# Norms of element i + 2 taken at the end of element i of the first pass, loops written out, setup led by x

**Trace summary.** One profiled execution on the slowest core, in us unless ns is written; L12 is line 12 of the kernel. 1 busy time (PEld: TensorE's weight loads), 2 busy tenths in 40 slices (PEclk: granted clock), 3 DMA queues, 4 the chain that ended last, 5 costly groups with the idle time before them and its releaser, 6 DMA issues.

```text
span 5011.3 us, 148164 instructions
## 1 busy us (share of the span) xinstructions
PE 3768.8 (75%) x64161; PEld 3022.3 (60%) x64161; DVE 2636.5 (53%) x6136; ACT 1350.5 (27%) x1909; POOL 1298.3 (26%) x1400
## 2 busy tenths in 40 slices
PE   1777777777777776857888888888888888889960
PEld 0555455545455554546777777777877777776630
DVE  5555554555555554225566566666666665663322
ACT  0333323332323332322222222222222222223310
POOL 2222222222222222442221222112221222102237
PEclk9898989898999988978998999999999989999985
DMA  2233333333333321533223333332223333303433
GB/s 45 59 71 67 66 66 67 65 70 67 61 63 61 61 59 41 158 113 75 50 53 66 66 66 61 62 62 60 49 47 59 66 66 63 61 20 121 129 107 101
DMA packets 262165, 347.07 MB, mean 69 GB/s; under 512 B 51832, under 2 KB 225880, under 8 KB 256864
## 3 DMA queue, kind: packets, MB, share of 16 engines
q1 hardware_dynamic: 223968, 250.64, 25.0%
q0 software_dynamic: 31424, 85.75, 5.6%
q10 hardware_dynamic: 6144, 1.06, 0.1%
HBM read 185.35 MB, written 150.91 MB: 67 GB/s over the span
## 4 chain that ended last, share of the span: by engine, by line
PE 50%; DVE 23%; issue 15%; DMA 5%; POOL 3%; ACT 3%; ACTq 1%; SPq 1%; DVEq 0%; POOLq 0%
PE ps L1910 5%; PE ps L1879 5%; DVE cm L1383 4%; DVE mcol L1379 4%; PE ps L1875 4%; PE ps L1901 3%; PE ps L1888 3%; PE ps L1894 3%; PE ps L1816 3%; DMA q_stack<-cpart 2%; POOL probs L773 2%; PE ps L1619 2%; PE ps L1576 2%; DVE negmax L1256 2%; PE ps L1999 2%
## 5 line engine op out<-in xcount | busy, mean ns | idle before, releaser
L920 ACT ACTIVATE probs<-ps 128x1024 f32<-128x1024 f32 x512 | 524.7, 1025 | 1565.8 <-PE ps L1901 1554.3
L1879 PE MATMUL ps<-q_stack,rel_stack 128*128 128x32 bf16 x16384 | 829.6, 193 | 67.2 <-issue 67.2
L1879 PEld LDWEIGHTS ps<-q_stack,rel_stack 128*128 128x128 bf16 x16384 | 629.7, 101 | 68.3 <-issue 68.3
L1379 DVE TENSOR_REDUCE mcol<-ps 128x256 f32<-128x1024 f32 x512 | 627.0, 1225 | 62.1 <-PE ps L1879 40.0
L1208 DVE TENSOR_REDUCE negmax<-ps 128x1 f32<-128x384 f32 (+6 forms) x528 | 415.1, 801 | 270.9 <-PE ps L1578 267.1
L1576 PE MATMUL ps<-k_stack,q_stack 128*128 128x128 bf16 (+3 forms) x1024 | 307.2, 358 | 187.2 <-DVE negmax L1208 114.2
L1383 DVE TENSOR_REDUCE cm<-ps 128x2 f32<-128x256 f32 x512 | 216.8, 424 | 418.1 <-PE ps L1888 416.5
L1875 PE MATMUL ps<-k_stack,probs 128*128 128x32 bf16 x8192 | 370.0, 178 | 56.6 <-DMA k_stack<-scr_rel_q 40.1
L832 ACT ACTIVATE probs<-ps 128x512 f32<-128x512 f32 (+2 forms) x512 | 339.1, 701 | 252.7 <-PE ps L1621 250.8
L1875 PE MATMUL ps<-k_stack,o_raw_win 128*128 128x32 bf16 x8192 | 371.4, 178 | 47.5 <-issue 38.6
L1875 PEld LDWEIGHTS ps<-k_stack,probs 128*128 128x128 bf16 x8192 | 333.2, 98 | 81.2 <-issue 64.6
(11 more groups left out here) (309 smaller groups left out, 7014.9 us busy)
## 6 DMA issues: line engine op xcount, KB each, us to landing
yd<-probs SPq DMA_DIRECT2D x78, 256.0 KB, 2.2
scr_mla_q<-q_plain SPq DMA_DIRECT2D x96, 128.0 KB, 2.4
scr_mla_k<-k_parts SPq DMA_DIRECT2D x96, 128.0 KB, 2.4
q_stack<-scr_mla_q SPq DMA_DIRECT2D x16, 768.0 KB
k_stack<-scr_mla_k SPq DMA_DIRECT2D x16, 768.0 KB
scr_win_q<-q_plain SPq DMA_DIRECT2D x96, 128.0 KB, 2.4
scr_win_k<-k_parts SPq DMA_DIRECT2D x96, 128.0 KB, 2.4
q_stack<-scr_win_q SPq DMA_DIRECT2D x16, 768.0 KB
```

What stands on the lines that cost most here:

```text
L920: nc.scalar.activation(pr[:, :, :, l:l + LB], PS[:, b:b + 2, :].rearrange("p b (k h l) -> p (b k) h l", k=2, h=H), ACT.Exp).then_inc(s_ex[ ...
L1379: v.tensor_reduce(mcol[:, t % 2], src, AX.X, ALU.max).then_inc(s_rm, 1)
L1879: last = mm(out[:, :, 2 * u:2 * u + 2], rel_stack[:, c:c + P], qe[:, :, l0 + 2 * u:l0 + 2 * u + 2], start=False, stop=True, skip_group_che ...
```

**Starting point.**

| what | value |
|---|---|
| median of 3 runs (lowest, highest) | 5015.34 us (5011.96, 5028.63) |
| the profiled execution's own time | 5013.16 us |
| its span | 5011.3 us |
| PE busy | 3768.8 us, 75% |
| DVE busy | 2636.5 us, 53% |
| ACT busy | 1350.5 us, 27% |
| POOL busy | 1298.3 us, 26% |
| mean granted clock of TensorE | 0.897 |

**Task.**

```python
x = L0_attn_x                                     # (16, 512, 128)
xn = _layernorm(x, axis=-1)
x = x + _L0_attn_ref(xn, ...)                     # 16 heads of 8, window of 32
      + _L0_ffn_ref(xn, ...)                      # see below
xn = _layernorm(x, axis=-1)
...                                               # second layer: attention with relative positions, MoE

def _L0_ffn_ref(x, g1, Wq, Wdkv, Wuk, Wuv, Wo, g2, gate_w, w1, w2):
    x = x + _mla(_rmsnorm(x, g1), Wq, Wdkv, Wuk, Wuv, Wo)     # causal attention, 16 heads of 8
    x = x + _moe(_rmsnorm(x, g2), gate_w, w1, w2)             # best 2 of 8 experts
    return x
```

**Change tried.** Three things are done at once.

- Norms: `first_norm_a` to `first_norm_d` of element i + 2 are taken at the end of element i of the first pass, between the copies of the window attention's output. Only element 1 is still normalised among the maxima, in element 0. POOL's two powers move with them.
- Loops: every `Fori` over elements becomes a Python loop, so that the program of each engine is straight.
- Setup: x of element 0 is loaded first. DVE clears four small things and normalises element 0, then clears the stack of the causal attention; the table of relative positions is stored and reloaded after the first stacks have been asked for, and the second stack is cleared after it. The keys' ones are written as 32-bit words. The centroids are loaded into `o_raw["mla"]`.

```diff
@@ SyncE
-            sp.dma_start(relx[:, 0:256], rel_t[:, tail:NREL]).then_inc(s_relx, 16)
-            sp.dma_start(relx[:, 256:256 + NREL], rel_t).then_inc(s_relx, 16)
+            load_x(0)
             with nc.allow_non_contiguous_dma(reason="one row repeated, and short biases"):
                 for dst, src in loads:
                     sp.dma_start(dst, src).then_inc(s_load, 16)
+            sp.dma_start(relx[:, 0:256], rel_t[:, tail:NREL]).then_inc(s_relx, 16)
+            sp.dma_start(relx[:, 256:256 + NREL], rel_t).then_inc(s_relx, 16)
...
+            def rel_table():
+                sp.wait_ge(s_vset, 4)
+                for p in range(3):
+                    sp.dma_start(rel_d[p], relp[:, p, :]).then_inc(s_rel_sp, 16)
+                sp.wait_ge(s_rel_sp, 48)
...
-            load_x(0)
             store_parts(0, "mla")
+            sp.wait_ge(s_vset, 3)
             load_stacks(0, "mla", 0)
+            rel_table()
+            sp.wait_ge(s_vset, 5)
             first_layer(0, True, False)
-            with sp.Fori(1, B - 1) as i:
+            for i in range(1, B - 1):
                 first_layer(i, False, False)
@@ GpSimd
             def first_layer(i, first, final):
-                if not final:
-                    power_of(i + 1, 0)
-                    power_of(i + 1, 1)
+                if first:
+                    power_of(1, 0)
+                    power_of(1, 1)
                 if not first:
                     scatter_rows(i - 1, 0, h2)
...
+                if i + 2 < B:
+                    power_of(i + 2, 0)
+                    power_of(i + 2, 1)
...
+            pool.wait_ge(s_load, NLOAD)
             keep_x(0)
@@ VectorE
             link0 = chain(s_link0, 100, 0)
-            v.memset(zero_b[:], 0.0).then_inc(s_vset, 1)
-            v.memset(zero_f[:], 0)
+            v.memset(zero_b[:], 0.0)
             v.memset(ones_b[:], 1.0)
             v.memset(rel_stack[:], 0.0)
-            for n in range(2):
-                v.memset(q_stack[n][:], 0.0)
-                v.memset(k_stack[n][0:96], 0.0)
-                v.memset(k_stack[n][96:P], 1.0)
...
+            v.memset(PS[:, 6:8, :], 0.0).then_inc(s_vset, 1)
...
-                    if n == 3 and not final:
-                        first_norm_a(i + 1)
-                    if n == 5 and not final:
-                        first_norm_b(i + 1)
-                    if n == 6 and not final:
-                        first_norm_c(i + 1)
-                    if n == 8 and not final:
-                        first_norm_d(i + 1)
+                    if n == 3 and first:
+                        first_norm_a(1)
...
+                after = i + 2 < B
+                if after:
+                    first_norm_a(i + 2)
                 copy_o_raw(i, "win", 0, 1)
+                if after:
+                    first_norm_b(i + 2)
                 weigh(i, 0)
-                copy_o_raw(i, "win", 1, 4)
+                copy_o_raw(i, "win", 1, 2)
+                if after:
+                    first_norm_c(i + 2)
+                copy_o_raw(i, "win", 2, 3)
+                if after:
+                    first_norm_d(i + 2)
+                copy_o_raw(i, "win", 3, 4)
+
+            def clear_stacks(n):
+                v.memset(q_stack[n][:], 0.0)
+                v.memset(k_stack[n][0:96], 0.0)
+                return v.memset(k_stack[n][96:P].bitcast(I32), ONES)
 
             first_norm_a(0)
             first_norm_b(0)
             first_norm_c(0)
             first_norm_d(0)
+            dve.wait_ge(s_const, NCONST)
+            dve.wait_ge(s_load, NLOAD)
...
+            dve.wait_ge(s_vset, 2)
+            clear_stacks(0).then_inc(s_vset, 1)
...
+            clear_stacks(1).then_inc(s_vset, 1)
+            dve.wait_ge(s_vset, 5)
             first_layer(0, True, False)
-            with dve.Fori(1, B - 1) as i:
+            for i in range(1, B - 1):
                 first_layer(i, False, False)
@@ TensorE
-            pe.wait_ge(s_vset, 2)
+            pe.wait_ge(s_vset, 1)
             mm(PS[:, 0, 0:1], before[:], ones_b[:, 0:1], start=True, stop=True).then_inc(s_pcol, 1)
             pe.wait_ge(s_load, NLOAD)
-            pe.wait_ge(s_vset, 3)
-            pe.wait_ge(s_rel_ld, 208)
...
-            with pe.Fori(1, B - 1) as i:
+            for i in range(1, B - 1):
                 first_layer(i, False, False)
...
-            with pe.Fori(0, B // 2 - 1) as u:
+            for u in range(B // 2 - 1):
                 second_layer(u * 2 + 1, 1, False, False)
                 second_layer(u * 2 + 2, 0, False, False)
```

More of the change, by code:

```diff
@@ L33, in two_layers @@
     LOW = -1e30
+    ONES = 0x3F803F80
     NREL = dram["rel_emb_t"].shape[1]
@@ L347, in two_layers @@
             (bv0[:], row("L0_attn_bv")), (bv1[:], row("L1_attn_bv")),
-            (hn[:].rearrange("p a b -> p (a b)"),
+            (o_raw["mla"][:, 0, :],
              dram["L1_ffn_centroid"].rearrange("(o e) d -> o (e d)", o=1)[:, 0:4 * D].to_broadcast([P, 4 * D])),
-            (h2[:].rearrange("p a b -> p (a b)"),
+            (o_raw["mla"][:, 1, :],
              dram["L1_ffn_centroid"].rearrange("(o e) d -> o (e d)", o=1)[:, 4 * D:8 * D].to_broadcast([P, 4 * D])),
@@ L398, in _, with load_x @@
             tail = NREL - 256
-            sp.dma_start(relx[:, 0:256], rel_t[:, tail:NREL]).then_inc(s_relx, 16)
-            sp.dma_start(relx[:, 256:256 + NREL], rel_t).then_inc(s_relx, 16)
+            def load_x(e):
+                sp.dma_start(x[:], dram["L0_attn_x"][e].rearrange("(j p) d -> p j d", p=P)).then_inc(s_x, 16)
+            load_x(0)
             with nc.allow_non_contiguous_dma(reason="one row repeated, and short biases"):
@@ L403, in _ @@
                     sp.dma_start(dst, src).then_inc(s_load, 16)
+            sp.dma_start(relx[:, 0:256], rel_t[:, tail:NREL]).then_inc(s_relx, 16)
+            sp.dma_start(relx[:, 256:256 + NREL], rel_t).then_inc(s_relx, 16)
             sp.wait_ge(s_vset, 1)
             sp.dma_start(zrow_d.rearrange("a (b c) -> (a b) c", c=P), zero_b[:]).then_inc(s_rel_ld, 16)
[L406 to L409, removed]
-            for n in range(2):
[L411 to L416, removed]
+            sp.wait_ge(s_rel_ld, 16)
+            def rel_table():
[3 more added lines that the diff above has]
+                sp.wait_ge(s_rel_sp, 48)
+                for n in range(2):
+                    for s, p in enumerate((0, 1, 2, 0, 1, 0)):
+                        sp.dma_start(rel_stack[64 * n + DH * s:64 * n + DH * s + DH, n:2 * T],
+                                     rel_d[p][:, 0:2 * T - n]).then_inc(s_rel_ld, 16)
             def store_parts(e, a):
@@ L444, in load_stacks @@
                     sp.dma_start(k_stack[par][0:6 * DH], scr[a, "k"]).then_inc(s_stk[a], 16)
-            def load_x(e):
-                sp.dma_start(x[:], dram["L0_attn_x"][e].rearrange("(j p) d -> p j d", p=P)).then_inc(s_x, 16)
             def store_meta(e, k):
@@ L537, in _ @@
             second_layer(0, 0, True)
-            with sp.Fori(0, B // 2 - 1) as u:
+            for u in range(B // 2 - 1):
                 second_layer(u * 2 + 1, 1, False)
@@ L720, in _ @@
             first_layer(0, True, False)
-            with pool.Fori(1, B - 1) as i:
+            for i in range(1, B - 1):
                 first_layer(i, False, False)
@@ L754, in _ @@
                 pool.wait_ge(s_ys[n], 16 * ROUNDS)
+            pool.wait_ge(s_vset, 6)
             prep(0, 0)
             prep(1, 1)
-            with pool.Fori(0, B // 2 - 1) as u:
+            for u in range(B // 2 - 1):
                 prep(u * 2 + 2, 0)
@@ L782, in _ @@
             act.wait_ge(s_load, NLOAD)
-            act.wait_ge(s_vset, 3)
             def copy_qk(e, a, n, bias, scale=1.0):
@@ L875, in _ @@
                 latent_input(0, n)
+            act.wait_ge(s_vset, 2)
             first_layer(0, True, False)
-            with act.Fori(1, B - 1) as i:
+            for i in range(1, B - 1):
                 first_layer(i, False, False)
@@ L941, in _ @@
             second_layer(0, 0, True, False)
-            with act.Fori(0, B // 2 - 1) as u:
+            for u in range(B // 2 - 1):
                 second_layer(u * 2 + 1, 1, False, False)
@@ L978, in _ @@
             link0 = chain(s_link0, 100, 0)
-            v.memset(zero_b[:], 0.0).then_inc(s_vset, 1)
-            v.memset(zero_f[:], 0)
+            v.memset(zero_b[:], 0.0)
             v.memset(ones_b[:], 1.0)
             v.memset(rel_stack[:], 0.0)
-            for n in range(2):
-                v.memset(q_stack[n][:], 0.0)
-                v.memset(k_stack[n][0:96], 0.0)
-                v.memset(k_stack[n][96:P], 1.0)
-            v.memset(crow[:], 0.0)
-            v.memset(negmax[:], 0.0)
@@ L1214, in first_layer @@
                         number(i - 1, 0)
-                    if n == 3 and not final:
-                        first_norm_a(i + 1)
-                    if n == 5 and not final:
-                        first_norm_b(i + 1)
```

(54 more changed lines are left out.)

**Predicted.** The prediction saw exposed waits in the setup, at loop returns, and among the maxima, where PE waits for an unpausing DVE. Savings of 30 + 45 + 59 = 134 us gave 4881 us, range 4835 to 4935 us.

**Outcome.** The kernel now needs 4.3% less time.

| | before | after |
|---|---|---|
| median | 5018.56 us (4 runs, 5011.96 to 5028.63) | 4802.93 us (4 runs, 4790.81 to 4812.11) |
| ratio after / before | | 0.9567, 95% interval 0.9540 to 0.9595 |
| span of the profiled execution | 5011.3 us | 4803.0 us |
| mean granted clock | 0.897 | 0.914 |

The kernel became 215.6 us faster.

A forecast was written before the change was run, and what follows sets the result against it.

The forecast's parts named there:

- a discount without a row behind it: Causal maxima: PE can't follow DVE fully, so 4.2 of the 5.0 us an element were counted.
- Norms, the piece that was sized too low: Causal maxima, first pass: DVE never pauses and PE waits; taking the norms out saves 4.2 us x 14 = 59 us.
- Norms, where they went: End of an element: DVE idles 2 to 3 us before each output copy, so the norms fit there for nothing.
- The earlier scatter: GpSimd's scatter and window stacks move some 9 us earlier, lessening or adding to the shift rows' wait; range only.
- Loops of the first pass: At 13 returns PE waits 2.9 us and the next group runs slower; straight code saves 13 x 3.5 = 45 us.
- Loops of the second pass: The same kind of gap also stands in written-out elements there, under heavy DMA traffic, so nothing was counted.
- Setup, sized 12 us too low: Before element 0: x first brings the transpose from 64.4 to near 30 us; table gives back 4 us; saves 30 us.
- The other side: Both passes: straight programs starve engines of instructions; 9 us more per element costs 288 us, about 5170 us; slower 0.04.

**Why the prediction was right in kind and 82 us short.**

The change put three things in one kernel: the norms of the next element were moved out of the causal maxima to the end of an element, the loops over elements were written out, and the setup was led by x. The measured gain is 215.6 us (5018.56 to 4802.93 us); the forecast was 30 + 45 + 59 = 134 us. The direction and the three mechanisms held; the size did not, and the time fell below the range that began at 4835 us. The largest miss is an effect counted as nothing: the causal attention behind the first maxima became 38.1 us shorter, 26.6 of them through an earlier load of the window stacks. Next come 21.8 us on the maxima, 11 of them by a discount without a row behind it, and 12.1 us on the setup.

The main cause is the place of the norms. With them alone put back among the maxima, and everything else as changed, the kernel took 0.0220 more of the time of the kernel before (ratio 0.9787 against 0.9567), about 110 us (uncertain by some 16 us), which is half of the whole gain. 73.8 us of it show in the stretch of the maxima, through DVE, and 40.4 us in the causal attention's second part, through GpSimd.

- **Norms, the piece that was sized too low.** The forecast read 5.0 us of DVE an element in the rows of the trace and then took 4.2, because "PE can't follow fully". PE followed fully. From an element's first causal maximum to the first copy of the shifts an element took 20.4 us before and 14.7 us after, 80.8 us over fourteen elements; the norms alone, put back, gave 73.8 us of it, 5.3 an element, and the loops 7.3 us. The reason stands in the timeline of after: DVE is still busy without a break from 816.66 us through eight maxima in a row, so it was, and still is, what bounds this stretch (13.8 us busy of 14.7, 18.7 of 20.4 before). Here the piece taken out of the engine that hardly pauses came back whole. The step that failed is the discount, 0.8 us an element or 11 us; the clock behind a loop's return, not counted for this stretch, gave most of the rest.
- **Norms, where they went.** That they cost next to nothing between the output copies held: before three of the four copies DVE still idles 0.84, 0.93 and 2.25 us, waiting for PE. From the division of the causal output to the last copy, fourteen elements took 542.9 us before and 554.6 after, but it was 544.8 us with the norms put back among the maxima, and 546.7 and 547.8 us in two kernels that kept them at the tail, so at most a few of these 11.7 us are theirs. The rest goes with the clock: PE's same work there took 411.2 us in after at a mean granted clock of 0.94, and 398.6 to 401.7 us in the other four at 0.95 to 0.96. Why the clock was lower in that run is open.
- **The earlier scatter, left out of the sum.** This is the step that failed by most. The forecast said that GpSimd's scatter and the window stacks would move earlier, which "may lessen or add to" the wait for the shift rows (the row maxima, which two copies of 8 KB put into the stack), gave it the range and counted nothing. It lessens it. The scatter used to stand behind the powers of the norms. When nothing but the scatter was held back in the changed kernel, by one wait, the stretch from the second copy of the shifts to the division grew by 50.7 us over fourteen elements and the kernel by about 29 us (ratio 0.9624). The small copies took 7.04 us with the stack's load issued 7.8 us before them, and 5.01 us with 9.8 us: they land some 14 to 15 us after that load's issue, whenever they start, so an earlier load brings them earlier. From before to after that stretch gave 26.6 us.
- **The first part of the causal attention, not in the sum either.** From the first copy of the shifts to the second, fourteen elements gave 11.5 us. PE was busy 16.7 us less there, at a mean granted clock of 0.90 instead of 0.86. With the norms put back among the maxima the clock was 0.86 again and the stretch 15.4 us longer. So PE's clock there goes with the place of the norms; through what is open.
- **Loops of the first pass, near.** Forecast: 13 returns of 3.5 us, 45 us. The gap between an element's last copy and the next one's first maximum went from 4.5 to 5.1 us down to 1.0, 49.3 us in all. With loops put back (12 returns in the first pass), the gap came back by 47.0 us and the kernel by about 43 us (ratio 0.9653): 3 us in which PE waits for nothing shown, and then a first group at a granted clock of 0.53, the lower level of 1.2 GHz, beside 1.00 without a loop. That slower clock lasts on into the maxima (0.89 beside 0.99), but costs only 7.3 us over fourteen elements there. The Trainium skill, "Runtime: NRT & Kernel Launch", section "Instruction fetch mechanics", says that a taken branch breaks the sequential prefetch of instructions and, where its target isn't in the two pages held, stalls until the target's page is fetched. The gap of the first pass, at returns and only there, fits it; the runs don't show the fetch itself.
- **Loops of the second pass, counted as nothing.** From its first to its last maximum this pass took 2213.3 and 2213.2 us with loops and 2200.7, 2203.2 and 2187.9 us without, one profile each. So writing them out saved some 10 us or more there, too; the three straight ones run the same code in this pass and differ by 15 us, so the size is rough.
- **Setup, sized 12 us too low.** Forecast 30 us, measured 42.1 us at the first maximum (108.9 to 66.8 us). The parameter loads had been read rightly as done by about 20 us, yet the transpose was put "near 30 us"; it came at 21.66 us, right behind the last load, which ends at 18.4 us. And the 4 us set aside for the table of relative positions ahead of x of element 1 were hardly asked for: element 0 took 22.4 instead of 21.8 us up to its first copy of the shifts, and 2.1 us less as a whole.
- **The other side.** Starvation of instructions in the long straight program was given as the way to a slower kernel. Nothing of it shows in the first pass: no such gap stands between elements, and 118.7 us an element (335.63 to 1760.09 us, twelve elements) became 107.0 us (280.33 to 1564.29 us).

In one line, by stretches of the two traces: setup 42.1, returns 49.3, maxima 80.8, the two stretches of the causal attention behind them 38.1, less 11.7 at the end of the elements, 1.6 in the first and the last element, and 8.2 after the first pass.

**What to carry to other kernels.**

Where an engine was busy almost without a break in a stretch and its partner waited for it, work taken out of that stretch came back in full here; discount it only by a row that shows the next limit. Then follow the moved work's helpers: what stood in their queues behind it starts earlier as well, and here that was worth 26.6 us. Look at a loop's return in the trace as at any other wait, with the clock of the first group after it, and count it times the returns. And where a stretch changes though nothing in it was touched, compare the engine's busy time and granted clock in it before looking for a wait.

**What the runs showed of the hardware.**

- Each return of a loop cost PE about 3 us of waiting for nothing that the profile shows (33 to 38 us over 11 to 13 returns in three windows), and at the return looked at the matrix products after it ran at a granted clock of 0.53 for some 2 us. Where the code was entered straight there was no such gap, and the same group ran at 1.00.
- Two copies of 8 KB took 4.2 to 8.0 us behind loads of 768 KB on another queue. The more head start the load had (5.1 to 10.4 us), the shorter they took: they landed 13.4 to 15.6 us after the load's issue. In the three elements whose traffic was looked at, it was all but over by then: in element 7 of after the busy share of the DMA engines was 1.02 at 858 to 860 us, 0.49 at 862 to 864 and 0.04 at 864 to 866, and the copies landed at 865.6 us. The Trainium skill, "DMA: Bandwidth & Descriptors", section "Queues, rings and completion order", has each DMA engine take turns between the queues packet by packet. Turns alone would let a small copy through while the load still runs; in these elements it came only when the load's traffic had ended, so the measurement decides here, and what holds the copy is not shown.
- In the second pass PE waits 2 to 10 us for nothing shown, about twice an element, with straight code as with loops (27 and 29 waits over 2 us). The busy share of the DMA engines was above 0.8 in 21 of the 27 with straight code, but as low as 0.04 in the rest. What PE waits for was not tried.
